# Flow stage of a two-stage sequence block: head sums with heads on partitions, x1 statistics a step later

## The chip, the cores and the metric

One core of a Trainium2 chip runs the whole program. The metric is the device time of one execution in microseconds, as the median of several runs. Everything is float32; the two large projections and the feed-forward matmuls use the float32r format on split operands.

## The reference, cut to what matters

The input x is 2 sequences of 2048 tokens, 256 wide. The program computes x + flow_attention(layernorm(x)) and adds a two-layer feed-forward/local-attention network of the layernormed result. The change concerns flow attention alone, with H = 16 heads of 16 features:

```
q = sigmoid(x @ Wq + bq); k = sigmoid(x @ Wk + bk); v = x @ Wv + bv
sink_incoming    = n / sum_d (q + EPS) * (cumsum(k) + EPS)
source_outgoing  = n / sum_d (k + EPS) * (cumsum(q) + EPS)
conserved_sink   = sum_d (q + EPS) * (cumsum(k * source_outgoing) + EPS) / n
conserved_source = sum_d (k + EPS) * (cumsum(q * sink_incoming) + EPS) / n
cs  = exp(conserved_source); competition = cs / cumsum(cs) * n
out = causal_dot(q * sink_incoming / n, k, v * competition) * sigmoid(conserved_sink)
```

n is the position counted from 1. Each `sum_d` runs over the 16 features of a head: a head sum. Four of them are needed for every token and head.

## The kernel before, in words

`flow_block` (lines 154 to 829) is the first stage and `layers_block` the second; they run one after the other. The flow stage walks over 16 tiles of 128 tokens, both sequences together. `step(t)` works on three tiles at once: the front on tile t (layernorm, transposes, q, k and v, first scan, first head sums), the middle on v = t-1 (weighting, second scan, second head sums) and the back on u = t-2 (scores, values, output projection, x1). Steps 0, 1, 16 and 17 are partial. Each engine has its own written order of instructions (one `step` function per engine: TensorE line 402, ScalarE 531, VectorE 668, GpSimd 795), and semaphores, one per product, tie them. Nothing plans or reorders: an instruction that waits holds up all that follow it on its engine.

q and k lie transposed, features on partitions and tokens along the free axis, in four groups g (q low, q high, k low, k high), so `prod` is [128 features, 4 groups, 2 sequences, 128 tokens].

- TensorE: `hT_stage` (300) transposes the normed input; `scores` (351) makes the score blocks of four heads at a time; `rT_stage` (334) transposes `nums`, which holds the two scaled reciprocals and the factor `fac`; `cs_stage` (364, 366) sums `cs` cumulatively; `v_stage` (319); `kt_stage` (358); `spread_stage` (340) multiplies `rT` [48, 256] by a 0/1 table so that a head's number lies on each of its 16 feature partitions; `qk_stage` (308); `values` (373, 382); `state_stage` (389); `head_sums` (329): `prod` of one group is the stationary operand and the 0/1 table `head_sum` [128, 8] moves, so tokens come out on partitions; `wo_stage` (397).
- ScalarE: copies of `hT`, `rT` and `k_tok` out of PSUM, `fac_spread`, the sigmoids, `hn` (516, `apply_in`), `x_normed` (522, `apply_x1`), `qk_back`, `alloc` (575) and `cs` (580).
- VectorE: `mask_scores` (652), `rcs` (674) and `comp` (678), the input's statistics (612, 603, 606), `wtd` (684), the scans (627), `prod` (635), `vb` (704), `oT` (660), `cons` (725), `s_new` (731), `x1` (740) and its statistics (619), `recip` (748), `recip_n` (750), the copy `r_q` (752), `fac` (758) and `hT_low` (665).
- GpSimd: `vs` (802), the bias on x (808), `rstd_` (789, 791, 793) for both layernorms, `cs_sum` (815) and `state` (819).

The first loads are issued by SP (x, ident, biases, tables, then further x) and ScalarE (weights). Six small loads count up one semaphore, `in_const`; `plain` waits for all of them. ScalarE calls it ahead of its first `hT` copy (line 538).

## Time and profile before

| | us |
|---|---|
| median of 3 runs (lowest, highest) | 1816.21 (1813.7, 1817.29) |
| the profiled execution | 1823.09 |
| its span, first to last instruction | 1821.2 |
| mean granted TensorE clock | 0.962 of 2.4 GHz |

All rows come from the profiled execution, so a sum over rows is made against 1823.09. The flow stage takes the first 407 us of the span. A timeline row gives start, busy time, engine, line and operands; successive starts on one engine show what an instruction costs the queue, since it begins before the one ahead has quite ended. Idle time is in brackets, with what ended it.

### The profile page before, as it was taken

How to read it: one execution, taken by the hardware profiler on the slowest of the kernel's cores; microseconds unless marked ns; L12 is line 12 of the kernel's file. 1: busy time of each engine (PE TensorE's matmuls, PEld its weight loads, DVE VectorE, ACT ScalarE, POOL GpSimd, SP SyncE). 2: the span in 40 equal slices, each digit the busy share in tenths (PEclk: the TensorE clock that was granted, in tenths of full speed). 3: DMA queues.
4: the chain of work that ended last, by engine and by line, in shares of the span. 5: the costliest groups of instructions: out<-in, count | busy, mean ns of one | idle time of the engine just before them, and what ended most of it. 6: DMA issues, size and time to landing. Idle time of an engine off the chain costs nothing.

```text
span 1821.2 us, 37589 instructions
## 1 busy us (share of the span) xinstructions
PE 1708.6 (94%) x14010; PEld 1475.5 (81%) x14010; DVE 1390.0 (76%) x3575; ACT 1020.7 (56%) x2317; POOL 653.9 (36%) x735
## 2 busy tenths in 40 slices
PE   5999999976999999999999999999999999999986
PEld 4888888855888888888888888888888888888876
DVE  4798989864787777777777787777777777777771
ACT  2444444432566656666566665655566665666661
POOL 1233333231333343333333344344434334444332
PEclk8899999977999999999999999999999999999996
DMA  5100000001001000000000001001000000000000
GB/s 175 58 13 13 13 13 13 13 24 43 20 4 39 4 4 5 4 5 4 4 6 4 4 5 50 20 15 50 16 22 16 16 16 16 16 17 16 22 15 25
DMA packets 44246, 38.21 MB, mean 21 GB/s; under 512 B 11272, under 2 KB 42096, under 8 KB 44064
## 3 DMA queue, kind: packets, MB, share of 16 engines
q1 hardware_dynamic: 42976, 34.75, 6.1%
q8 instruction: 112, 1.84, 0.4%
q10 hardware_dynamic: 1088, 1.05, 0.2%
q14 instruction: 70, 0.57, 0.1%
HBM read 23.21 MB, written 8.39 MB: 17 GB/s over the span
## 4 chain that ended last, share of the span: by engine, by line
PE 40%; DVE 20%; DMA 8%; issue 6%; ACT 2%; POOL 1%; DVEq 0%; POOLq 0%; SPq 0%; ACTq 0%
PE psum L1203 13%; PE psum L1124 9%; DMA hs<-x 8%; PE psum L1179 7%; PE psum L1186 4%; DVE r_wide L1603 4%; PE psum L1150 3%; PE psum L1164 2%; DVE probs L1580 2%; DVE t L1539 2%; DVE t L1540 1%; DVE kT L1568 1%; DVE hn L1635 1%; DVE x L1657 1%; POOL rstd L1785 1%
## 5 line engine op out<-in xcount | busy, mean ns | idle before, releaser
L1396 ACT ACTIVATE probs<-probs,nmax,rn 128x256 f32<-128x256 f32 x512 | 300.7, 589 | 130.1 <-DVE nmax L1588 130.1
L1124 PE MATMUL psum<-wqkv,hT 128*128 128x512 f32 x1152 | 303.2, 409 | 14.6 <-ACT sq L1371 9.2
L1766 POOL TENSOR_TENSOR rn<-ss,mhalf 128x8 f32<-128x8 f32 x64 | 133.6, 2088 | 450.1 <-DVE ss L1553 450.1
L1203 PE MATMUL psum<-h2T,w 128*128 128x256 f32 (+1 forms) x2112 | 285.8, 289 | 1.4 <-DVE h2T L1640 1.4
L1203 PEld LDWEIGHTS psum<-h2T,w 128*128 128x128 f32 (+1 forms) x2112 | 262.0, 189 | 8.7 <-issue 5.3
L1124 PEld LDWEIGHTS psum<-wqkv,hT 128*128 128x128 f32 x1152 | 210.1, 191 | 72.6 <-issue 25.9
L1580 DVE CUSTOM_DVE_ANT_0 probs<-psum,mask 128x256 f32<-128x256 f32 x512 | 195.6, 419 | 40.2 <-PE psum L1150 40.1
L1796 POOL TENSOR_TENSOR hid<-gate,hid 128x256 fp32r<-128x256 f32 x192 | 146.1, 761 | 170.0 <-ACT hid L1430 167.5
L1424 ACT ACTIVATE gate<-psum,b 128x256 f32<-128x256 f32 x192 | 91.3, 475 | 178.6 <-PE psum L1203 175.1
L1646 DVE SCALAR_TENSOR_TENSOR gate<-psum,b,gate 128x256 f32<-128x256 f32 x192 | 92.5, 482 | 121.7 <-ACT gate L1424 121.5
L1216 PE MATMUL psum<-w,hid 128*128 128x256 f32 (+2 forms) x1088 | 155.2, 293 | 2.8 <-POOL hid L1796 2.8
L1216 PEld LDWEIGHTS psum<-w,hid 128*128 128x128 f32 (+2 forms) x1088 | 136.5, 191 | 25.6 <-issue 13.3
L1157 PE MATMUL psum<-ident,probs 128*128 128x128 f32 x1024 | 131.7, 281 | 16.7 <-ACT probs L1396 16.7
L1150 PE MATMUL psum<-kT,qT 64*128 64x256 f32 x1024 | 132.3, 398 | 11.4 <-DVE kT L1568 11.4
L1157 PEld LDWEIGHTS psum<-ident,probs 128*128 128x128 f32 x1024 | 116.1, 144 | 30.8 <-ACT probs L1396 22.7
L1150 PEld LDWEIGHTS psum<-kT,qT 64*128 64x128 f32 x1024 | 102.2, 192 | 32.5 <-issue 25.2
L1179 PE MATMUL psum<-probsT,v 128*64 128x128 f32 x2048 | 127.6, 278 | 0.8 <-ACT r_spread L1411 0.8
L1186 PE MATMUL psum<-wo,oT 128*128 128x256 f32 x512 | 126.3, 390 | 1.9 <-DVE oT L1613 1.8
L1179 PEld LDWEIGHTS psum<-probsT,v 128*64 128x64 f32 x2048 | 112.1, 138 | 17.9 <-issue 16.8
L1382 ACT COPY qT<-psum 128x512 f32<-128x512 f32 x64 | 37.5, 587 | 130.8 <-PE psum L1140 127.6
L1186 PEld LDWEIGHTS psum<-wo,oT 128*128 128x128 f32 x512 | 93.1, 192 | 17.9 <-DVE oT L1613 6.2
L1767 POOL TENSOR_TENSOR rn<-ss,mhalf 128x8 f32<-128x8 f32 x64 | 105.1, 1642 | 0.0
(158 smaller groups left out, 3334.3 us busy)
## 6 DMA issues: line engine op xcount, KB each, us to landing
raw<-in_wqkv SPq DMA_DIRECT2D x3, 1536.0 KB, 7.4
x<-in_x SPq DMA_DIRECT2D x32, 128.0 KB, 2.1
x_scratch<-f_x SPq DMA_DIRECT2D x16, 256.0 KB, 2.1
x1t<-x_scratch SPq DMA_DIRECT2D x16, 256.0 KB, 4.0
out<-x SPq DMA_DIRECT2D x16, 256.0 KB, 2.1
hs<-x SPq DMA_DIRECT2D x64, 63.5 KB
raw<-in_w SPq DMA_DIRECT2D x6, 640.0 KB, 5.5
tab<-in_tables SPq DMA_DIRECT2D x1, 2048.0 KB, 11.7
```

The costliest lines, as they stand in the source:

```text
L1124: mm = nc.tensor.matmul(psum[:, bank, :], hT[:, b, a, c, 1 - c:1 - c + P], wqkv[:, m, c, j * INNER:(j + 1) * INNER], start=(n == 0), stop= ...
L1150: mm = nc.tensor.matmul(psum[:, n // 2, (n % 2) * 256:(n % 2 + 1) * 256], qT[r:r + DH, h // 2, :], kT[r:r + DH, b, h // 2], start=True, st ...
L1157: mm = nc.tensor.transpose(psum[:, n // 4, (n % 4) * P:(n % 4 + 1) * P], probs[:, n // 2, n % 2, :], ident[:])
L1179: mm = nc.tensor.matmul(psum[r:r + DH, bank, c * P:(c + 1) * P], v[:, b, s, h * DH:(h + 1) * DH], probsT[:, n // 4, (n % 4) * P:(n % 4 + 1 ...
L1186: mm = nc.tensor.matmul(psum[:, bank, 0:D], oT[:, c, :], wo[:, c, :], start=(c == 0), stop=(c == INNER // P - 1))
L1203: mm = nc.tensor.matmul(psum[0:n, UP_BANK[r], g * 256:(g + 1) * 256], w1[:, m, c, f0:f0 + n], h2T[:, a, c, :], start=(k == 0), stop=(k == 5))
L1216: mm = nc.tensor.matmul(psum[:, 4, b * D:(b + 1) * D], hid[0:n, a, f, b * P:(b + 1) * P], w2[0:n, m, f * D:(f + 1) * D], start=(f == 0 and ...
L1396: a = nc.scalar.activation(one, one, ACT.Exp, bias=nmax[:, h:h + 1], scale=rn[:, b, h:h + 1], accum_out=psm[:, h:h + 1])
L1580: a = nc.vector.tensor_tensor_reduce(probs[:, n].rearrange("p s j -> p (s j)"), psum[:, n // 2, (n % 2) * 256:(n % 2 + 1) * 256], mask[:, ...
L1766: nc.gpsimd.tensor_tensor(rn[:, b, HEADS:2 * HEADS], ss[:, b, HEADS:2 * HEADS], mhalf[:, 0:HEADS], ALU.pow).then_inc(rnorm_k, 1)
L1767: nc.gpsimd.tensor_tensor(rn[:, b, 0:HEADS], ss[:, b, 0:HEADS], mhalf[:, 0:HEADS], ALU.pow).then_inc(rnorm_q, 1)
L1796: nc.gpsimd.tensor_tensor(out, gate[0:n, r % 3, :], hid[0:n, 0, r, :].bitcast(F32), ALU.subtract).then_inc(hid_low, 1)
```

## The change

`head_sums` is replaced. In `row_sums` the table `head_rows` [128, 32] for one sequence is stationary and `prod` moves, 128 tokens wide; group g writes PSUM partitions 32g to 32g+31, of which 16 carry 2 sequences x 8 heads. All first head sums are made so; of the second ones the q half is, and the k half keeps the old form. The reciprocals, `recip_n`, `cons_q`, `alloc` and `fac` then have heads on partitions and tokens along the free axis, so `rT_stage`, its ScalarE copy and `r_q` go. The spread takes the new [128, 4, 2, 128] table against `recip_n` or `fac`, one sequence at a time. The factors n and 1/n come from a new table `crow` [128, 128 + 16 + 2048]. On VectorE `rcs` and `comp` move ahead of the mask of sequence 0 (both masks stay on VectorE), the x1 statistics move from the end of a step to the next step, behind that mask, and `hT_low` goes ahead of `fac`. The variance's epsilon is added on GpSimd. ScalarE's `apply_x1` moves behind the sigmoids and `apply_in`. `raw` now shares the memory of `st`, and NCONST and NRESET rise to 8 and 9 loads and resets.

```diff
+def head_rows():
+    f = np.arange(P)
+    j = np.arange(RG)
+    out = [(j[None, :] // (P // FD) % B == b) & (j[None, :] % (P // FD) == f[:, None] // FD) for b in range(B)]
+    return np.stack(out, axis=1).astype(np.float32)
...
+    out = np.zeros((P, 2 * DC, B, P), np.float32)
+    for g in range(2 * DC):
+        for b in range(B):
             for f in range(P):
-                out[a * FH + c * (P // FD) + f // FD, a * DC + c, f] = 1
+                out[g * RG + b * (P // FD) + f // FD, g, b, f] = 1
     return out
...
+def count_rows(nt):
+    n = np.arange(P, dtype=np.float32) + 1
+    first = np.broadcast_to(np.arange(nt, dtype=np.float32)[None, :] * P, (P, nt))
+    inv = 1 / (np.arange(nt * P, dtype=np.float32) + 1)
+    return np.concatenate([np.broadcast_to(n, (P, P)), first, np.broadcast_to(inv, (P, nt * P))], axis=1).astype(np.float32)
...
+            sp.dma_start(rows_of[:], w["head_rows"]).then_inc(n, 16)
+            sp.dma_start(crow[:], w["count_rows"]).then_inc(n, 16)
...
-            def head_sums(t, i, bank, ready, made):
-                pe.wait_ge(S[ready], t + 1)
+            def row_sums(i, groups, bank):
...
                 for b in range(B):
-                    for g in range(2 * DC):
-                        n = (b * 2 * DC + g) * G
-                        mm = nc.tensor.matmul(psum[:, bank, n:n + G], prod[:, i, g, b, :], head_sum, start=True, stop=True)
-                mm.then_inc(S[made], 1)
-            def rT_stage():
+                    for g in groups:
+                        mm = nc.tensor.matmul(psum[g * RG:(g + 1) * RG, bank, 0:P], rows_of[:, b, :], prod[:, i, g, b, :],
+                                              start=(b == 0), stop=(b == B - 1), skip_group_check=True)
+                return mm
+            def sums1(t):
+                pe.wait_ge(S["prod1"], t + 1)
+                row_sums(0, range(2 * DC), 4).then_inc(S["sums1"], 1)
+            def sums2(t):
+                pe.wait_ge(S["prod2"], t + 1)
+                row_sums(1, range(DC), 0)
                 for b in range(B):
-                    mm = nc.tensor.transpose(psum[0:3 * FH, 4, b * P:(b + 1) * P], nums[:, b].rearrange("p a h -> p (a h)"), ident[:])
-                mm.then_inc(S["rT_ps"], 1)
...
-                for g in groups:
-                    bank = 4 + g // 2 if g < 2 * DC else 7
-                    mm = nc.tensor.matmul(psum[:, bank, (g % 2) * NP:(g % 2 + 1) * NP], spread[:, g, :],
-                                          rT[:].rearrange("p b n -> p (b n)"), start=True, stop=True)
-                mm.then_inc(S[made], 1)
+                    for c in range(DC):
+                        n = P + (b * DC + c) * G
+                        mm = nc.tensor.matmul(psum[:, 0, n:n + G], prod[:, 1, DC + c, b, :], head_sum, start=True, stop=True)
+                mm.then_inc(S["sums2"], 1)
+            def spread_stage():
+                for g in range(2 * DC):
+                    for b in range(B):
+                        n = (g % 2) * NP + b * P
+                        mm = nc.tensor.matmul(psum[:, 4 + g // 2, n:n + P], spread[:, g, b, :], recip_n[:], start=True, stop=True)
+                mm.then_inc(S["spread_ps"], 1)
+            def fac_stage():
+                for c in range(DC):
+                    for b in range(B):
+                        n = c * NP + b * P
+                        mm = nc.tensor.matmul(psum[:, 7, n:n + P], spread[:, c, b, :], fac[:], start=True, stop=True)
+                mm.then_inc(S["fac_ps"], 1)
...
+                    pe.wait_ge(S["cons_q_done"], u + 1)
+                    pe.wait_ge(S["cons_k_done"], u + 1)
...
-                if middle:
-                    pe.wait_ge(S["recip_n1"], v + 1)
                 if back:
-                    pe.wait_ge(S["fac_done"], u + 1)
...
-                if middle or back:
-                    rT_stage()
-                if back:
...
+                    pe.wait_ge(S["recip_n1"], v + 1)
...
                         pe.wait_ge(S["rcs_done"], u + 1)
-                if middle or back:
...
+                    spread_stage()
...
+                    pe.wait_ge(S["fac_done"], u + 1)
...
-                    spread_stage(range(2 * DC, 3 * DC), "fac_ps")
+                    fac_stage()
...
-                    head_sums(v, 1, 0, "prod2", "sums2")
+                    sums2(v)
...
-                    head_sums(t, 0, 4, "prod1", "sums1")
+                    sums1(t)
...
-                if middle or back:
-                    act.wait_ge(S["rT_ps"], t)
-                    nc.scalar.copy(rT[:].rearrange("p b n -> p (b n)"), psum[0:3 * FH, 4, 0:NP]).then_inc(S["rT_kept"], 1)
...
-                    if u >= 1:
-                        apply_x1(u - 1)
...
+                if u >= 1:
+                    apply_x1(u - 1)
...
-                    nc.scalar.activation(alloc[:], cons[:, 0], ACT.Sigmoid).then_inc(S["alloc_done"], 1)
...
+                    nc.scalar.activation(alloc[:], cons_q[:], ACT.Sigmoid).then_inc(S["alloc_done"], 1)
...
+                    act.wait_ge(S["cons_k_done"], v + 1)
...
-                    nc.scalar.activation(cs[:], cons[:, 1], ACT.Exp).then_inc(S["cs_done"], 1)
+                    nc.scalar.activation(cs[:], cons_k[:], ACT.Exp).then_inc(S["cs_done"], 1)
...
-                dve.wait_ge(S["mv_" + tag], t + 1)
-                nc.vector.tensor_scalar(ve[:, i], mv[:, i, :, 1], LN_EPS, None, ALU.add).then_inc(S["ve_" + tag], 1)
...
-                    mask_scores(u, 0)
                     dve.wait_ge(S["cs_cum"], u + 1)
...
+                if back:
+                    mask_scores(u, 0)
+                if u >= 1:
+                    norm_x1(u - 1)
...
+                    nc.vector.tensor_tensor(cons_q[:], psum[0:2 * RG, 0, 0:P], inv_n[0:2 * RG, bass.ds(v * P, P)], ALU.mult).then_inc(S["cons_q_done"], 1)
+                    if back:
                         dve.wait_ge(S["cs_done"], v)
-                    nc.vector.tensor_scalar(cons[:].rearrange("p a b h -> p b a h"), psum[:, 0, 0:2 * B * FH].rearrange("p (b a h) -> p b a h", b=B, a=2),
...
+                    nc.vector.tensor_scalar(cons_k[:].rearrange("p b h -> p (b h)"), psum[:, 0, P:P + B * FH],
...
-                if back:
-                    norm_x1(u)
...
+                    nc.vector.reciprocal(recip[:, t % 2], psum[:, 4, 0:P]).then_inc(S["recip1"], 1)
...
                     if middle:
...
-                    nc.vector.reciprocal(recip[:].rearrange("p b a h -> p (b a h)"), psum[:, 4, 0:2 * B * FH]).then_inc(S["recip1"], 1)
...
-                    nc.vector.tensor_scalar(recip_n.rearrange("p b a h -> p b (a h)"), recip[:].rearrange("p b a h -> p b (a h)"),
-                                            count[:, 0, bass.ds(t, 1)], None, ALU.mult).then_inc(S["recip_n1"], 1)
-                    nc.vector.tensor_copy(r_q[:, t % 2], recip[:, :, 0, :]).then_inc(S["rq_kept"], 1)
+                        dve.wait_ge(S["spread_ps"], v + 1)
+                    nc.vector.scalar_tensor_tensor(recip_n[:], n_row, n_first[:, bass.ds(t, 1)], recip[:, t % 2], ALU.add, ALU.mult).then_inc(S["recip_n1"], 1)
+                if more:
+                    low(t + 1)
...
-                    nc.vector.tensor_tensor(fac, alloc[:], r_q[:, v % 2], ALU.mult).then_inc(S["fac_done"], 1)
...
+                    if back:
+                        dve.wait_ge(S["fac_ps"], u + 1)
+                    nc.vector.tensor_tensor(fac[0:2 * RG], alloc[:], recip[0:2 * RG, v % 2], ALU.mult).then_inc(S["fac_done"], 1)
...
+            norm_x1(nt - 1)
...
+                pool.wait_ge(S["mv_" + tag], t + 1)
+                nc.gpsimd.tensor_tensor(ve[:, i], mv[:, i, :, 1], eps[:], ALU.add).then_inc(S["ve_" + tag], 1)
...
+                if u >= 1:
+                    rstd_("x1", 1, u - 1)
...
-                    rstd_("x1", 1, u)
...
+            rstd_("x1", 1, nt - 1)
```

## Rows read from the trace of the kernel before

**Rows 1.** The page, part 1: busy us of each engine, share of the span.

```profile
PE 1708.6 (94%) x14010; PEld 1475.5 (81%) x14010; DVE 1390.0 (76%) x3575; ACT 1020.7 (56%) x2317; POOL 653.9 (36%) x735
```

**Rows 2.** Waits, 74 to 361 us: us in total, times, longest.

```profile
DVE f_wtd L684 <- PE f_psum L340: 13.0, 13, 2.9
...
DVE f_st L652 <- PE f_psum L351: 5.8, 4, 1.5
```

**Rows 3.** Timeline of VectorE, one step: start us, busy us, what.

```profile
202.74 0.43 DVE L660 TENSOR_TENSOR f_oT<-f_psum,f_fac_spread 128x256 f32<-128x256 f32 x1 [0.39 <-PE f_psum L382]
...
206.76 0.28 DVE L725 TENSOR_SCALAR f_cons<-f_psum,f_count 128x64 f32<-128x64 f32 x1
...
207.55 0.68 DVE L740 TENSOR_TENSOR f_x<-f_psum,x 128x512 f32<-128x512 f32 x1
208.27 0.76 DVE L619 BATCH_NORM_STATS2 f_stats<-f_x 128x6 f32<-128x256 f32 x2
...
209.34 0.17 DVE L606 TENSOR_SCALAR f_ve<-f_mv 128x2 f32<-128x2 f32 x1
209.42 0.56 DVE L748 RECIPROCAL f_recip<-f_psum 128x64 f32<-128x64 f32 x1
210.01 0.26 DVE L750 TENSOR_SCALAR f_nums<-f_recip,f_count 128x64 f32<-128x64 f32 x1
...
210.97 2.28 DVE L652 TENSOR_TENSOR f_st<-f_psum,f_consts 128x2048 f32<-128x2048 f32 x1
213.17 0.35 DVE L674 RECIPROCAL f_rcs<-f_psum 128x32 f32<-128x32 f32 x1
...
215.61 1.23 DVE L684 TENSOR_TENSOR f_wtd<-f_psum,f_qk 128x1024 f32<-128x1024 f32 x1 [0.65 <-PE f_psum L340]
...
224.24 0.42 DVE L660 TENSOR_TENSOR f_oT<-f_psum,f_fac_spread 128x256 f32<-128x256 f32 x1 [0.38 <-PE f_psum L382]
```

**Rows 4.** Timeline of TensorE, the same step.

```profile
201.49 1.08 PE L382 MATMUL f_psum<-f_st,f_vs 128*32 128x128 f32 x32
202.50 1.16 PE L389 MATMUL f_psum<-f_vs,f_k_tok 128*128 128x128 f32 x8
203.50 1.85 PE L329 MATMUL f_psum<-f_consts,f_prod 128*128 128x8 f32 x16
205.20 1.97 PE L397 MATMUL f_psum<-f_wo,f_oT 128*128 128x256 f32 x8
...
213.62 2.83 PE L340 MATMUL f_psum<-f_rT,f_spread 48*128 48x256 f32 x12 [0.32 <-issue]
```

**Rows 5.** Timeline of VectorE: line 740 thirteen steps apart.

```profile
74.38 0.68 DVE L740 TENSOR_TENSOR f_x<-f_psum,x 128x512 f32<-128x512 f32 x1
...
363.65 0.68 DVE L740 TENSOR_TENSOR f_x<-f_psum,x 128x512 f32<-128x512 f32 x1
```

**Rows 6.** First and last of seven windows; third number from the end: granted clock.

```profile
105.00:108.40 3.40, 3.40 (x28) 3.02 (x21) 2.73 (x3) 1.67 (x2) 2.62 (x4) 0.50 0.00 0
...
343.90:347.30 3.40, 3.22 (x16) 3.20 (x17) 3.37 (x5) 0.37 (x1) 0.14 (x1) 0.51 0.01 3
```

**Rows 7.** Timeline of TensorE: the first head sums.

```profile
23.69 3.55 PE L329 MATMUL f_psum<-f_consts,f_prod 128*128 128x8 f32 x16 [5.56 <-DVE f_prod L635]
```

**Rows 8.** Timeline of ScalarE: its first copy of hT.

```profile
10.16 0.59 ACT L538 CAST f_hT<-f_psum 128x512 fp32r<-128x512 f32 x1 [1.12 <-DMA f_spread<-in_head_spread]
```

**Rows 9.** Windows: the last two numbers are DMA share and GB/s.

```profile
2.00:10.00 8.00, 1.09 (x4) 0.71 (x4) 3.22 (x9) 4.12 (x6) 1.84 (x4) 1.00 0.95 269
42.00:50.00 8.00, 4.22 (x23) 4.13 (x23) 4.02 (x6) 4.69 (x9) 0.00 (x0) 0.60 1.06 370
```

**Rows 10.** Timeline of GpSimd, the same step as rows 3.

```profile
217.18 2.07 POOL L793 TENSOR_TENSOR f_off<-f_zero,f_mr 128x2 f32<-128x2 f32 x1
```

**Rows 11.** Timeline of TensorE at half clock: values, step 16.

```profile
374.44 1.22 PE L373 MATMUL f_psum<-f_qk_back,f_state 128*128 128x128 f32 x4
375.59 1.94 PE L382 MATMUL f_psum<-f_st,f_vs 128*32 128x128 f32 x32
```

More of the change, by code:

```diff
@@ L34 @@
 FD = D // FH
+RG = 32
 FLOW_EPS = 1e-6
@@ L78, in flow_masks @@
     return np.concatenate([tri, head_sum, block, odd, np.ones((P, P), np.float32)], axis=1)
+def head_rows():
[3 more added lines that the diff above has]
+    return np.stack(out, axis=1).astype(np.float32)
 def head_spread():
-    out = np.zeros((3 * FH, 3 * DC, P), np.float32)
-    for a in range(3):
-        for c in range(DC):
+    out = np.zeros((P, 2 * DC, B, P), np.float32)
+    for g in range(2 * DC):
+        for b in range(B):
             for f in range(P):
-                out[a * FH + c * (P // FD) + f // FD, a * DC + c, f] = 1
+                out[g * RG + b * (P // FD) + f // FD, g, b, f] = 1
     return out
+def count_rows(nt):
[3 more added lines that the diff above has]
+    return np.concatenate([np.broadcast_to(n, (P, P)), first, np.broadcast_to(inv, (P, nt * P))], axis=1).astype(np.float32)
 def counts(nt):
@@ L185, in flow_block @@
         ones = consts[:, 2 * P + G + 1:3 * P + G + 1]
-        spread = sb("spread", [3 * FH, 3 * DC, P])
+        spread = sb("spread", [P, 2 * DC, B, P])
+        rows_of = sb("rows_of", [P, B, RG])
+        crow = sb("crow", [P, P + nt + nt * P])
+        n_row = crow[:, 0:P]
+        n_first = crow[:, P:P + nt]
+        inv_n = crow[:, P + nt:P + nt + nt * P]
         count = sb("count", [P, 2, nt])
@@ L196, in flow_block @@
         zero = sb("zero", [P, B])
+        eps = sb("eps", [P, B])
         hn = sb("hn", [P, B, D])
@@ L205, in flow_block @@
         prod = sb("prod", [P, 2, 2 * DC, B, P])
-        recip = sb("recip", [P, B, 2, FH])
-        nums = sb("nums", [P, B, 3, FH])
-        recip_n = nums[:, :, 0:2, :]
-        fac = nums[:, :, 2, :]
-        rT = sb("rT", [3 * FH, B, P])
-        r_q = sb("r_q", [P, 2, B, FH])
-        cons = sb("cons", [P, 2, B, FH])
-        alloc = sb("alloc", [P, B, FH])
+        recip = sb("recip", [P, 2, P])
+        recip_n = sb("recip_n", [P, P])
+        fac = sb("fac", [P, P])
+        cons_q = sb("cons_q", [2 * RG, P])
+        cons_k = sb("cons_k", [P, B, FH])
+        alloc = sb("alloc", [2 * RG, P])
         fac_spread = sb("fac_spread", [P, DC, B, P])
@@ L224, in flow_block @@
         st = sb("st", [P, B, 4, 512])
+        raw = st[:, 0].rearrange("p r n -> p (r n)")[:, 0:DC * 3 * D].rearrange("p (c n) -> p c n", c=DC)
         s_new = sb("s_new", [P, B, D])
@@ L251, in flow_block @@
         block = ctx.enter_context(nc.Block())
-        NCONST = 16 * 6
-        NRESET = 8
+        NCONST = 16 * 8
+        NRESET = 9
         def plain(eng):
@@ L778, in _ @@
             nc.gpsimd.memset(vs[:], 0.0).then_inc(S["reset"], 1)
-            nc.gpsimd.memset(nums[:], 0.0).then_inc(S["reset"], 1)
+            nc.gpsimd.memset(fac[:], 0.0).then_inc(S["reset"], 1)
             nc.gpsimd.memset(zero[:], 0.0).then_inc(S["reset"], 1)
+            nc.gpsimd.memset(eps[:], LN_EPS).then_inc(S["reset"], 1)
             nc.gpsimd.memset(cs_sum[:], 0.0).then_inc(S["cs_added"], 1)
@@ L1888 @@
         "counts": counts(n // P),
+        "head_rows": head_rows(),
+        "count_rows": count_rows(n // P),
     }
```

23 lines of the change are left out of this document (6 added, 17 removed).

## Prediction, before the changed kernel was run

> **What bounds the kernel now.** I read the page first. Its engine totals put TensorE first, at 94% of the span [rows 1], but they average over two stages: the change touches only the flow stage, the first 407 us of 1821. So the next view was the waits inside that stage [rows 2]: from 74 to 361 us VectorE waits 13.0 us, 13 times, for the spreading matmuls, and 5.8 us, 4 times, for the score matmuls. Then one step's timeline, engine by engine [rows 3, 4]. A step is 21.50 us there: the second `oT` product starts at 202.74 and the next one at 224.24. VectorE stands still for 0.65 us (before `wtd`) and 0.38 us (before `oT`) of it, TensorE for some 0.6 us. Both are nearly full, so what counts is the loop that ties them. Read it backwards: `oT` at 224.24 waits for the values, the last of an unbroken TensorE run that was released by `wtd` (215.61); `wtd` waits for the spread, which starts at 213.62 with an idle 0.32 ahead of it; and that waits for `rcs` on VectorE (213.17 to 213.52), which stands behind the 2.20 us mask. From the mask back to `oT` at 202.74 VectorE runs without a gap. So the step is 12.87 us from `oT` to `wtd` plus 8.63 from `wtd` to the next `oT`, and the first part holds a wait on TensorE that exists only because `rcs` comes late.
>
> A second thing sets the stage. The x1 additions at 74.38 and 363.65 are 13 steps apart [rows 5]: 289.27 us, 22.25 a step and not 21.50. The granted clock explains it: seven stretches of about 3.4 us, the first at 105.0 and the last at 343.9, stand at 0.50 to 0.51 of the 2.4 GHz level, so at 1.2 GHz [rows 6], though TensorE is shown busy nearly throughout. They cost 289.27 - 13 x 21.50 = 9.8 us, 1.40 each; the 1.46 us waits for scores are that. Ahead of each lies one of two pieces of the step: the eight-column sums of `prod` with transposes and 16-row scores, or the 48-row spread and the idle ahead of it.
>
> **The change part by part.** (1) Sums of step t. Now 8 matmuls in 16 instructions with 8 columns moving, line 329, 1.85 us busy [rows 4]. New: also 16 instructions, 128x32 weights against 128 columns, going round four column tiles. The line 382 row is exactly that shape: 32 in 1.01 us (201.49 to 202.50), 0.032 each. So 0.54, a gain of 1.3 us on TensorE. Bounds: 0.5, and 16 x 0.125 = 2.0 if the tiles did not overlap, at the pitch of line 389 (8 in 1.00 us). I take the row of the same shape. (2) Sums of step t-1: 8 instructions over two tiles, 8 x 0.064 = 0.5, and 8 of the old kind, 0.9: 1.4, a gain of 0.4. (3) `rT_stage` goes: its transposes with the idle ahead of them, half a microsecond, and ScalarE's copy. (4) The spread: twelve instructions of 256 columns, 2.83, become 24 of 128 columns at 0.125, 3.0: 0.2 dearer; the first sixteen, for which `wtd` waits, take 2.0 against 1.85. TensorE's own work so falls from 20.9 to some 19.2 us a step.
>
> The Trainium skill has a rule against this: by "TensorEngine Tiling (Array Packing)", Key Properties, a change of tiling mode, as against a change of tile, first drains TensorE. The two new column-tiled groups bring four such changes a step. The values stage changes modes the same way now, and its cost is inside the 1.0 us a batch of its rows; even 0.1 us a change would fall on TensorE's slack, so the sum stays as it is by both.
>
> (5) VectorE, between `oT` and `wtd`. The two `ve` additions go to GpSimd. At 209.34 to 209.42 one takes 0.08 and the wait for `mv` ahead of it 0.11, so 2 x 0.19 = -0.38. The x1 statistics no longer follow the addition that they read: 207.55 to 208.27 is 0.72 where 0.60 would do, -0.12. `recip` grows from 64 to 128 columns: 347 ns for 32 and 558 for 64 [rows 3] give 6.6 ns a column, so 0.98 us, +0.42; bounds 0 and +0.56 (twice the row). `recip_n` with 128 columns instead of 64, +0.09; the `r_q` copy goes, -0.08; `fac` 128 columns instead of 32, +0.08; `cons` becomes two instructions, +0.17 (one is 0.19 now, start to start). Together +0.18, bounds -0.3 and +0.5. (6) `rcs` and `comp` go ahead of the mask. `rcs` needs the cumulative sum on TensorE. After the values come state 1.0, sums 1.4, wo 1.8, sums 0.55, `hT` 0.6, scores 1.0 and the cumulative sum 0.4 (starts of rows 4, with (1) and (2)): 6.75, about 7.0 once landed, and VectorE arrives at 7.7. (7) So the spread no longer waits for `rcs`. What is late next is `hT_low`: VectorE finishes it 7.6 us after `oT`, then v 1.5, transposes 0.55, spread 2.0 with 0.2 of latency: 11.95. VectorE's own work gets it to `wtd` at 12.22 + 0.18 = 12.40. The wait is covered with 0.45 to spare, and the step is 12.40 + 8.63 = 21.03, 0.47 less than now. The second part, `wtd` to `oT`, holds nothing that changes. Over 13 steps -6.1; bounds -0.1 and -0.9 a step, so -1 to -11.
>
> (8) The later x1 normalisation. GpSimd gets two small additions (0.2 us each) and does the x1 chain after the input's. Its last little operation takes 2.07 us instead of 0.20 when it falls under VectorE's scan [rows 10]. The chain then ends near 17.6 us after `oT`, ScalarE takes it up at 20, and its result is wanted by the x1 addition at 26: covered by 5 us. By "GPSIMD Engine Reference", Specifications, the trace is no accident: GpSimd contends with VectorE instructions that read two operands from SBUF. With either reading the 5 us stay. ScalarE's `qk_back` copy comes 1.1 us later and is wanted only 3 us after its end.
>
> (9) The clock. The 8-column sums, the emptiest piece, are replaced by columns at full width, and the spread reads 128 rows instead of 48. Against that TensorE gets a new idle of 0.9 us ahead of v and 0.3 ahead of qk. No row shows the balance. Bounds: no dip, -9.8, and one a step, 13 x 1.40 - 9.8 = +8.4. I take four instead of seven, -4.2, because the idle that comes is smaller than the 1.85 us of 8-column work that goes.
>
> (10) Loads ahead of the first step. The spread table grows from 144 to 512 KB, a 32 KB table and one of 128 x 2192 floats, 1096 KB, come in: 1496 KB more, 1.53 MB, all counted by `in_const`. ScalarE's first `hT` copy already waits for that semaphore, until 10.16 [rows 8]. From 2 to 10 us the queues move 269 GB/s at 0.95 busy; later, with big transfers, 370 [rows 9]. So 5.7 or 4.1 us later; some of the x and bias transfers that now finish in the same time fall behind the tables, which takes up to 1.4 off. I take +4.5, bounds +2.7 and +5.7. Nothing hides it, since all of step 0 stands behind this copy. (11) In the fill steps TensorE is at 1.2 GHz and everything waits for it: the first sums take 3.55 us [rows 7]. The column-tiled row at that clock is 32 in 1.87 [rows 11], so 0.9 for 16: -2.5 in each of steps 0 and 1; the spread is 0.2 to 0.9 dearer at 0.29 for 128 columns against 0.40 or more for 256. Together -4.8. (12) The last steps: at t = 16 the spread now waits for `rcs` as well, and without input statistics the two steps at the end gain 0.4 and 1.2; against that the first mask of the last step now stands behind `rcs` and `comp`, +0.6, and the last x1 chain has one more GpSimd operation, +0.3: -0.7.
>
> The sum: -6.1 - 4.2 + 4.5 - 4.8 - 0.7 = -11.3 us. The profiled execution took 1823.09 us (span 1821.2), 6.9 above the median of the runs, 1816.21; it becomes 1811.8, and the median 1804.9. **I predict 1805 us.**
>
> **The rivals.** *The tables arrive late and the dips stay* at seven: -6.1 + 5.7 - 4.8 - 0.7 = -5.9, 1810. For it: the copy has no slack now. Against it: the large transfers ran at 370 GB/s. *The clock falls once a step*, because TensorE now stands idle 0.9 us ahead of v_stage, next to thin work: its place is between the cumulative sum and v. A dip there makes 128-column instructions, of which there are now more, take 0.29 instead of 0.125 [rows 4, 11]; I price it at 1.7 us: 13 x 1.7 - 9.8 = +12.3, and with the rest (-7.1) +5.2: 1821.4, slower. It decides from about ten dips in 13 steps. For it: the dips already come with TensorE shown busy. Against it: six of 13 steps escape a dip now, beside wider stretches of nearly empty work. *The column tiles don't overlap*: the sums take 2.0 instead of 0.54, `recip` waits a microsecond, the step is 22.0 and the fill gains nothing: +6.5 + 4.5 + 1, 1828. Against it stands the row of the same shape. *The loop doesn't give*: GpSimd, ScalarE or a dearer reciprocal keeps the step near 21.4, with five dips: -1.3 - 2.8 - 1.0 = -5.1 and late tables, 1812 to 1816, no measurable change.
>
> **How the numbers follow.** Forecast 0.58 (1798 to 1810), tables and seven dips 0.18, loop doesn't give 0.12, clock once a step 0.08, tiles 0.04. The measurement can tell about 0.2% from no change, 3.6 us. Faster is the forecast, most of the second case and a little of the fourth: 0.79; within 0.2% 0.12; slower 0.09. The range 1797 to 1815 takes in no dips at all with the loop's better bound below and the late tables above, and leaves out the slower cases and a part of the fourth.
>
> **What the profile after would show.** The step in stretches at full clock: 21.0 (21.5 or more: point 7 wrong). No wait of `wtd` for the spread. `recip` 0.98 us. The sums of step t: 16 instructions within 0.6 us. ScalarE's first `hT` copy at 14.7 instead of 10.16. The number of half-clock stretches between 74 and 361 us: four; ten or more would make the forecast wrong in sign. The second stage from 407 us on should be the same length; if it moves by over 2 us, the phase of the clock has moved it, and the sum above says nothing of that.

## The result and the profile after

| us | before | after |
|---|---|---|
| median of 4 runs each, same chip | 1816.75 (1813.7 to 1822.71) | 1798.82 (1797.39 to 1799.64) |
| the profiled execution | 1823.09 | 1799.64 |
| its span | 1821.2 | 1797.9 |
| mean granted TensorE clock | 0.962 | 0.973 |

The ratio of the two is 0.9887, 95% interval [0.9862, 0.9912]: faster by 1.1%. On the 1816.21 of the forecast that is 1795.7; I had said 1805 with a range from 1797. The direction is right, the gain (18 us by the medians, 20.5 by the ratio) is well above the 11.3 I had worked out, and by the ratio the time lies just under the range.

The gain is found again in the first stage. VectorE's x1 additions, thirteen steps apart, answer to [rows 5] (start, busy, engine, line, operands):

```profile
72.23 0.67 DVE L776 TENSOR_TENSOR f_x<-f_psum,x 128x512 f32<-128x512 f32 x1
...
341.72 0.67 DVE L776 TENSOR_TENSOR f_x<-f_psum,x 128x512 f32<-128x512 f32 x1
```

These are 269.49 us, where it was 289.27. With them and the last x1 addition (402.67 before, 379.83 after) the difference of the spans, 23.3 us, comes apart:

| us | forecast | measured |
|---|---|---|
| loop, 13 steps at full clock | -6.1 | -10.0 (21.50 to 20.73 a step) |
| half-clock stretches in those steps | -4.2 (7 to 4) | -9.8 (7 to 0) |
| fill and tables, up to 72.23 | -0.3 | -2.15 |
| last steps | -0.7 | -0.9 |
| second stage | 0 | -0.5 |

The profiled execution of the kernel before had seven stretches and was slower than all four that the median is taken from, so its loss to stretches is probably above the usual one, which no trace shows: by the medians the gain is 17.9, by the two profiled executions 23.45.

VectorE in one step, which answers to [rows 3]:

```profile
191.81 0.42 DVE L692 TENSOR_TENSOR f_oT<-f_psum,f_fac_spread 128x256 f32<-128x256 f32 x1 [0.38 <-PE f_psum L425]
...
195.83 0.28 DVE L758 TENSOR_TENSOR f_cons_q<-f_psum,f_crow 64x128 f32<-64x128 f32 x1
...
197.38 0.94 DVE L779 RECIPROCAL f_recip<-f_psum 128x128 f32<-128x128 f32 x1
198.36 0.35 DVE L784 SCALAR_TENSOR_TENSOR f_recip_n<-f_crow,f_recip 128x128 f32<-128x128 f32 x1
198.63 0.68 DVE L697 TENSOR_TENSOR f_hT<-f_psum,f_hT 128x512 fp32r<-128x512 f32 x1
...
202.17 0.74 DVE L651 BATCH_NORM_STATS2 f_stats<-f_x 128x6 f32<-128x256 f32 x2
...
204.03 1.19 DVE L718 TENSOR_TENSOR f_wtd<-f_psum,f_qk 128x1024 f32<-128x1024 f32 x1
...
212.54 0.42 DVE L692 TENSOR_TENSOR f_oT<-f_psum,f_fac_spread 128x256 f32<-128x256 f32 x1 [0.38 <-PE f_psum L425]
```

From `oT` to `wtd` it is now 12.22 us without a wait, and 8.51 from there to the next `oT`. `wtd` waited 13 times for the spread and now does so once, for 0.2 us. The waits view between 72 and 342 us, which answers to [rows 2], has these two waits left that recur in the loop (us in total, times, longest):

```profile
PE f_psum L335 <- DVE f_wtd L718: 5.0, 12, 0.7
DVE f_oT L692 <- PE f_psum L425: 4.8, 13, 0.4
```

TensorE in the same step, which answers to [rows 4]:

```profile
192.66 0.63 PE L356 MATMUL f_psum<-f_prod,f_rows_of 128*32 128x128 f32 x8
193.22 1.06 PE L370 MATMUL f_psum<-f_consts,f_prod 128*128 128x8 f32 x8
...
196.04 0.64 PE L356 MATMUL f_psum<-f_prod,f_rows_of 128*32 128x128 f32 x16
196.61 0.66 PE L327 MATMUL f_psum<-ident,f_hn 128*128 128x128 f32 x4
...
199.46 1.66 PE L346 MATMUL f_psum<-f_wqkv,f_hT 128*128 128x256 f32 x12 [0.53 <-DVE f_hT L697]
...
205.28 1.70 PE L335 MATMUL f_psum<-f_hT,f_wqkv 128*128 128x256 f32 x12 [0.39 <-DVE f_wtd L718]
```

The sixteen column-tiled sums take 0.57 us of the queue instead of 1.7 (196.04 to 196.61). TensorE now stands idle in two places, 0.53 us ahead of v and 0.39 ahead of q and k.

The windows view over 75 to 361 us says how the clock stood (us; busy time and instructions of TensorE, weight load, VectorE, ScalarE, GpSimd; granted clock; DMA share; GB/s). First the kernel before, then the kernel after:

```profile
75.00:361.00 286.00, 281.19 (x3179) 249.01 (x3178) 257.45 (x432) 132.15 (x231) 94.26 (x127) 0.96 0.04 14
```

```profile
75.00:361.00 286.00, 270.44 (x3488) 235.06 (x3488) 272.79 (x429) 132.69 (x227) 111.91 (x160) 0.99 0.04 14
```

TensorE is shown busy for 10.8 us less in the same stretch, and its clock is higher. The half-clock windows of [rows 6] have no counterpart in the thirteen steps of the kernel after.

### The profile page after: what moved, and what is told of

Read it like the earlier page. It is cut to its first block, busy times and chain, and to the rows that moved or that the text cites. A ratio compares the mean times of both kernels' runs of the same rounds, so it can differ in the third digit from the quotient of the medians.

```text
span 1797.9 us, 37905 instructions
## 1 busy us (share of the span) xinstructions
PE 1670.8 (93%) x14168; PEld 1437.6 (80%) x14168; DVE 1389.5 (77%) x3543; ACT 1013.2 (56%) x2300; POOL 665.9 (37%) x768
## 4 chain that ended last, share of the span: by engine, by line
PE 41%; DVE 20%; DMA 8%; issue 6%; ACT 2%; POOL 1%; DVEq 0%; POOLq 0%; SPq 0%; ACTq 0%
PE psum L1241 13%; PE psum L1162 9%; DMA hs<-x 8%; PE psum L1217 7%; PE psum L1224 4%; DVE r_wide L1641 4%; PE psum L1188 3%; DVE probs L1618 2%; PE psum L1202 2%; DVE t L1577 2%; DVE t L1578 1%; DVE kT L1606 1%; DVE hn L1673 1%; DVE x L1695 1%; POOL rstd L1823 1%
## 5 line engine op out<-in xcount | busy, mean ns | idle before, releaser
L1195 PEld LDWEIGHTS psum<-ident,probs 128*128 128x128 f32 x1024 | 116.4, 144 | 30.7 <-ACT probs L1434 22.7
```

Of the source, the lines that this page charges most:

```text
L1195: mm = nc.tensor.transpose(psum[:, n // 4, (n % 4) * P:(n % 4 + 1) * P], probs[:, n // 2, n % 2, :], ident[:])
```

## The experiments

Twelve kernels were run. "Step" is the distance between two x1 additions where the clock is full, "stretches" counts the half-clock ones among the thirteen steps of the profiled execution, and each ratio is against runs of the kernel before on the same chip in the same session (medians there 1819.14, 1819.01 and 1818.6; for the kernel after, the 1816.75 above). Of every kernel one execution has a trace, so each count of stretches is that of one execution, while the ratios rest on 4 to 10. A stretch is 3.4 us long where nothing else is said.

| kernel | step | stretches | median | ratio |
|---|---|---|---|---|
| before | 21.50 | 7 | see above | 1 |
| before, sums move 64 columns | 21.50 | 2 | 1818.53 | 0.9985 [0.9965, 1.0005] |
| before, spread reads 128 rows | 21.50 | 3, one of 6.8 us | 1815.8 | 0.9967 [0.9948, 0.9987] |
| before, both of these | 21.50 | 0 | 1812.1 | 0.9952 [0.9933, 0.9971] |
| before, `rcs` and `comp` ahead of the mask | 21.13 | 4 | 1816.99 | 0.9974 [0.9945, 1.0003] |
| the same and x1 statistics later | 21.98 | 8 | 1834.47 | 1.0075 [1.0049, 1.01] |
| after | 20.73 | 0 | 1798.82 | 0.9887 [0.9862, 0.9912] |
| after, spread reads 64 rows | 20.70 | 0 | 1798.64 | 0.988 [0.985, 0.9909] |
| after, mask first again | 21.07 | 0 | 1804.41 | 0.9908 [0.9877, 0.9939] |
| after, x1 statistics in their own step | 21.30 | 6 | 1814.63 | 0.9968 [0.9954, 0.9983] |
| the same, idle filled with matmuls | 21.23 | 0 | 1806.1 | 0.9925 [0.9899, 0.9951] |
| after, tables loaded late | 20.70 | 0 | 1790.61 | 0.9835 [0.9805, 0.9865] |
| after, scores early | 20.26 | 0 | 1792.17 | 0.9847 [0.9818, 0.9876] |
| after, both of these | 20.26 | 0 | 1789.17 | 0.9827 [0.9791, 0.9863] |

### Which thin work brings the clock down

Three kernels put nothing but padding into the kernel before. In the first, the head sums move 64 columns instead of 8, of which 8 are used.

```diff
-  n = (b * 2 * DC + g) * G
-  mm = nc.tensor.matmul(psum[:, bank, n:n + G], prod[:, i, g, b, :], head_sum, start=True, stop=True)
+  n = (b * 2 * DC + g) * 64
+  mm = nc.tensor.matmul(psum[:, bank, n:n + 64], prod[:, i, g, b, :], consts[:, P:P + 64], start=True, stop=True)
```

> The kernel before, but each of the head-sum matmuls moves 64 columns of the constants instead of 8 (the 56 others are not read), so the same 16 instructions stream eight times as many columns at the same count of weight loads. Theory (the 8-column sums are what goes ahead of the other three stretches): step unchanged at 21.50 us, stretches 4 instead of 7, about 4 us less. Rival (columns play no part, only rows or idle time): 6 or 7 stretches, no change.

Measured: step 21.50 as before, two stretches where the theory had said four, both right behind the spread. The traced execution was among the faster of its ten (mean clock 0.969, the ten from 0.962 to 0.970), and by the ratio, 0.9985 with an interval that includes 1, no gain is shown. Windows around the first of them:

```profile
187.50:190.90 3.40, 3.08 (x18) 2.30 (x16) 2.64 (x9) 1.59 (x4) 2.62 (x3) 0.98 0.00 0
190.90:194.30 3.40, 3.40 (x27) 3.17 (x28) 2.91 (x3) 1.85 (x2) 2.80 (x4) 0.52 0.02 5
```

Its spread had begun at 188.01 after an idle 0.32. In the second kernel the spread table and `rT` are padded with zeros from 48 to 128 rows; the transposes that make `rT` and ScalarE's copy of it grow with them.

```diff
-    out = np.zeros((3 * FH, 3 * DC, P), np.float32)
+    out = np.zeros((P, 3 * DC, P), np.float32)
...
-        nums = sb("nums", [P, B, 3, FH])
-        rT = sb("rT", [3 * FH, B, P])
+        nums = sb("nums", [P, B, P // FH, FH])
+        rT = sb("rT", [P, B, P])
```

> The kernel before, but nums, rT and the spread table are padded with zeros from 48 to 128 rows: the same twelve spread instructions, with all 128 rows read instead of 48; the table is 384 KB instead of 144 KB, which puts the start some 0.9 us later. Theory (thin rows in the spread are what goes ahead of four of the seven half-clock stretches): step unchanged at 21.50 us at full clock, stretches 3 instead of 7, mean clock up from 0.962, about 4 to 5 us less in all. Rival (rows play no part): 6 or 7 stretches, +1 us.

Measured: step 21.50, three stretches, from about 203, 292 and 336 us on, all some 3 to 4 us after an x1 addition, which is behind the eight-column sums, the transposes and the 16-row scores. None begins behind the spread, but the first is twice as long as the others, 6.8 us, and runs on under its step's spread: that step took 24.08 us. The third has both edits.

> Both paddings in the kernel before: 128 rows in the spread and 64 columns in the head sums. Theory: no half-clock stretch between 74 and 361 us, all steps 21.50 us, so 9.8 us less in the profiled run of 1823, less the 0.9 of the larger table: about 1809 to 1814. Rival (the idle time that the change took from the loop ended the stretches, not the fuller matmuls): stretches stay at 4 or more.

Measured: no stretch in thirteen steps, all 21.50, 279.87 us together. In these traces each padding leaves no stretch that begins at its own place, and both together leave none, while no instruction leaves the step. That both together raise the clock does not rest on one trace: the ten executions had a mean clock of 0.970 to 0.976, the 31 of the kernel before 0.955 to 0.969. It isn't quite even, though: the ten lie in two groups, 1806.2 to 1809.5 at a mean clock of 0.974 to 0.976 and 1814.7 to 1816.0 at 0.970, and only one of the first group has a trace. Where the second group loses its time is not known.

For the new arithmetic the rows can be tried the other way: the spread and `fac` read 64 of the 128 rows.

```diff
-  ... spread[:, g, b, :], recip_n[:], ...
+  ... spread[64 * (g // 2):64 * (g // 2) + 64, g, b, :], recip_n[64 * (g // 2):64 * (g // 2) + 64], ...
```

> The changed kernel, but each spread and fac matmul reads only the 64 rows in which its group lies, not 128; same count, same columns. Theory (the full rows of the spread keep the clock up): half-clock stretches come back between 72 and 342 us, one to four of them, behind the spread; 1 to 5 us more. Rival (the new column-tiled sums and the shorter idle alone keep it up): none, same time. The step at full clock stays 20.73 us in either.

Measured: 1798.64, step 20.70, no stretch. The theory that the change needs its 128-row spread for the clock falls. In the new step half the rows are enough.

### The order of rcs, comp and the mask

In the kernel before, `rcs` and `comp` are put ahead of the mask of sequence 0, and nothing else is done.

```diff
-                    mask_scores(u, 0)
                     dve.wait_ge(S["cs_cum"], u + 1)
                     nc.vector.reciprocal(rcs[:] ...
                     nc.vector.scalar_tensor_tensor(comp[:] ...
+                    mask_scores(u, 0)
```

> The kernel before with one edit: rcs and comp ahead of the mask of sequence 0 on VectorE. Theory 1 (the order of rcs frees the loop; what is left is TensorE's own queue): the spread no longer waits for rcs, but rT still waits for fac, so a step at full clock is 21.50 - 0.32 = 21.2 us, and the half-clock stretches between 74 and 361 us stay (5 to 7): about 1812 us. Rival (the order is the whole loop gain of the change): a step of 20.7 us, 1806 us. Second rival (the order gives nothing): 21.5.

Measured: step 21.13, 0.37 less, four stretches. So the wait of TensorE that the prediction saw is real and worth 0.37 a step by itself, though the time, 1816.99, is not shown to differ from the kernel before (0.9974, up to 1.0003).

This trace says more about the clock than the order was tried for. Ahead of the spread, which still reads 48 rows, TensorE no longer idles 0.32 us, and no stretch begins behind the spread. All four begin behind the sums, at 99.5, 164.4, 229.2 and 294.1 us, where no idle is shown. So at the spread the thin rows brought stretches only with the idle ahead of them, and at the sums the thin work brought them without one, as far as one execution tells. Why every third step has one and the two like it between have none, is not shown.

Now the reverse, the kernel after with the mask first:

> The changed kernel with one part undone: the mask of sequence 0 again ahead of rcs and comp. Theory (with TensorE's part shortened, the order has stopped to matter): rcs ends 2.2 us later, at 10.17 us after the second oT product, so the spread starts 0.66 us later than now and is through at 12.2, just when VectorE arrives: a step of 20.7 to 20.8 us, total within 1.5 us of the changed kernel. Rival (the order is what frees the loop): 21.3 to 21.5 us a step, 8 to 11 us more.

Measured: 1804.41, step 21.07, 0.34 more. TensorE in that step:

```profile
201.38 2.02 PE L377 MATMUL f_psum<-f_recip_n,f_spread 128*128 128x128 f32 x16 [0.56 <-DVE f_rcs L706]
203.24 1.06 PE L384 MATMUL f_psum<-f_fac,f_spread 128*128 128x128 f32 x8
204.22 0.50 PE L394 MATMUL f_psum<-f_qk_back 16*128 16x128 f32 x8
204.55 0.40 PE L394 MATMUL f_psum<-f_q_odd,f_qk_back 32*128 32x128 f32 x8
204.88 1.71 PE L335 MATMUL f_psum<-f_hT,f_wqkv 128*128 128x256 f32 x12
```

The spread waits 0.56 us for `rcs`, and from there to q and k TensorE runs unbroken: q and k begin at 204.88, 0.2 after `wtd` (203.44, 1.23 long) is done, because the spread of `fac` and the scores stand in front. The second part of the step is then 8.70 us long, not 8.51. The order costs time through that queue, 0.15 us in the first part of the step and 0.19 in the second; the measured 21.07 lies between the theory's step and the rival's, so neither had the size.

### The x1 statistics

In the kernel after, the x1 statistics return to the end of their own step, with GpSimd's chain.

```diff
-                if u >= 1:
-                    norm_x1(u - 1)
...
+                    norm_x1(u)
```

> The changed kernel with the x1 statistics back in the step of their x1, ahead of the reciprocal, and the GpSimd chain back at the end of its step. Theory (hT_low is what is late next): recip, recip_n and hT_low come 1.07 us later, v and the spread after them, the spread is through at 12.6 us after oT where VectorE arrives at 12.3: a step of 21.1 us, +5 us in all. Rival (VectorE's sum alone sets the step, and that is the same): 20.8 us, +1.5 us for the one wait of 0.12 us.

Measured: 1814.63, so nearly 16 us of the gain are gone, three times what the theory said. The step is 21.30 at full clock (21.1 expected), and six stretches are back, which neither theory had. TensorE, in a step at full clock and in one with a stretch:

```profile
163.34 1.67 PE L346 MATMUL f_psum<-f_wqkv,f_hT 128*128 128x256 f32 x12 [1.57 <-DVE f_hT L697]
...
184.96 2.55 PE L346 MATMUL f_psum<-f_wqkv,f_hT 128*128 128x256 f32 x12 [1.64 <-DVE f_hT L697]
```

The statistics hold up `hT_low`, so TensorE, through with its sums early, idles 1.57 us ahead of v, after sums, transposes and scores. All six stretches begin 0.4 to 1.5 us behind the start of v. Is it the idle that does it? The next kernel is this one with six matmuls of 128 columns on constants put into that idle; they write where `wo_stage` writes later, and nothing reads them.

```diff
+                    if back:
+                        for _ in range(6):
+                            nc.tensor.matmul(psum[:, 6, 0:P], tri, ident[:], start=True, stop=True)
                     v_stage()
```

> The changed kernel with the x1 statistics back in their own step (as in the run with six half-clock stretches and 1.57 us of TensorE idle ahead of v), and in that idle stretch six more 128-column matmuls of constants (twelve instructions, about 1.5 us) into a bank that v overwrites. Theory (TensorE standing idle between the cumulative sum and v brings the half-clock stretches): the step stays 21.30 us at full clock, the stretches between 71 and 358 us fall from 6 to 0 or 1, and the total from 1814.6 to about 1805. Rival (they come from another place, or from the longer step meeting the clock's rhythm): 4 or more stay, and the total is the same or more.

Measured: 1806.1, no stretch. The median falls by 8.5 us. The step did not get shorter to speak of (21.23), while the thirteen steps took 276.34 us instead of 286.86: of these 10.5 us all but 0.9 are the clock. The idle is gone:

```profile
179.72 0.39 PE L409 MATMUL f_psum<-f_cs_sum,f_consts 128*128 128x32 f32 x2
179.94 1.58 PE L474 MATMUL f_psum<-ident,f_consts 128*128 128x128 f32 x12
181.66 1.69 PE L346 MATMUL f_psum<-f_wqkv,f_hT 128*128 128x256 f32 x12
```

Useless work in an idle of the engine made the kernel faster. The Trainium skill, "TensorE: Matmul & The Clock Gate", section "A second HAM failure mode: psum-queue depth-cycling", tells of a kernel in which frequent micro-idles between groups of matmuls made the clock go back and forth between its two levels. The traces agree here, with 1.57 us of idle in each step and six stretches, none once it is filled. The idle was not needed everywhere: with `rcs` first in the kernel before, four stretches came where no idle is shown.

The last kernel here asks whether the later statistics help without the new arithmetic: the kernel before, with `rcs` and `comp` first and the x1 statistics a step later.

```diff
                 if back:
                     mask_scores(u, 0)
+                if u >= 1:
+                    norm_x1(u - 1)
...
-                    norm_x1(u)
```

> The kernel before with the two moves of the change and none of its new arithmetic: rcs and comp ahead of the mask, the x1 statistics (with their GpSimd and ScalarE parts) a step later. Theory (the moves free the loop up to TensorE's own 20.9 us of queue; the new sums are needed to go lower): fac and so rT come 1.1 us earlier, TensorE runs without a gap, a step of 20.9 us at full clock; half-clock stretches stay, 3 to 7, since the 8-column sums and the thin spread stay: 1808 to 1812. Rival (the moves are the whole gain): 20.7 us, no stretches, 1800.

Measured: 1834.47, slower than the kernel before by 0.75%, against what both theories had expected. VectorE shows why:

```profile
326.91 0.68 DVE L740 TENSOR_TENSOR f_x<-f_psum,x 128x512 f32<-128x512 f32 x1
328.26 0.56 DVE L746 RECIPROCAL f_recip<-f_psum 128x64 f32<-128x64 f32 x1 [0.67 <-PE f_psum L329]
...
330.55 0.36 DVE L671 RECIPROCAL f_rcs<-f_psum 128x32 f32<-128x32 f32 x1 [0.49 <-PE f_psum L366]
```

The x1 statistics had stood where VectorE would otherwise wait for the old sums, which take 1.1 us longer than the new ones. Taken away, they leave 1.16 us of waiting, and their 1.0 us are then paid again behind the mask. `wtd` comes late, TensorE idles 0.97 us for it ahead of q and k, and that is where seven of the eight stretches begin:

```profile
313.39 2.42 PE L308 MATMUL f_psum<-f_hT,f_wqkv 128*128 128x256 f32 x12 [0.97 <-DVE f_wtd L684]
```

```profile
311.00:314.40 3.40, 2.43 (x27) 1.88 (x26) 3.30 (x8) 1.87 (x2) 1.96 (x4) 0.95 0.01 2
314.40:317.80 3.40, 3.40 (x28) 2.95 (x28) 2.27 (x3) 0.00 (x0) 2.43 (x4) 0.55 0.00 0
```

The four kernels that all have `rcs` and `comp` first make a square (step, stretches); "new sums" stands for all of the change but the later statistics, so for the new spread, the tables and the earlier `hT_low` too:

| | x1 statistics in their own step | a step later |
|---|---|---|
| old sums | 21.13, 4 | 21.98, 8 |
| new sums | 21.30, 6 | 20.73, 0 |

At full clock neither half of the change gains anything alone: the new sums cost 0.17 us a step, the later statistics 0.85, and together they gain 0.40. The ratios, stretches and all, are to be read against the square's first corner, `rcs` and `comp` ahead of the mask, which stands at 0.9974. The new sums alone come to 0.9968, no difference that shows; the later statistics alone to 1.0075, 1.0% behind it; both together to 0.9887, 0.9% ahead.

### The loads, and a shorter loop

The spread table and `crow` are loaded behind x of step 1, with a semaphore of their own, waited for at their first use.

```diff
-            sp.dma_start(spread[:], w["head_spread"]).then_inc(n, 16)
-            sp.dma_start(crow[:], w["count_rows"]).then_inc(n, 16)
...
             load_x(1)
+            sp.dma_start(spread[:], w["head_spread"]).then_inc(S["in_tables"], 16)
+            sp.dma_start(crow[:], w["count_rows"]).then_inc(S["in_tables"], 16)
```

> The changed kernel, but the spread table and the row of counts are loaded behind the x tile of step 1 and have a semaphore of their own, awaited only ahead of recip_n in step 0 and of the spread in step 1. Theory (nothing hid the tables): ScalarE's first hT copy at about 9.9 us instead of 14.31, all that follows 4.4 us earlier: 4 us less, 1795. Rival (the fill is bound by TensorE at half clock, whose stretches stay where they are in time): less than 1.5 us gained.

Measured: 1790.61. ScalarE's first `hT` copy, which answers to [rows 8], first in the kernel after and then here:

```profile
14.31 0.59 ACT L574 CAST f_hT<-f_psum 128x512 fp32r<-128x512 f32 x1 [4.86 <-DMA f_crow<-in_count_rows]
```

```profile
10.38 0.58 ACT L576 CAST f_hT<-f_psum 128x512 fp32r<-128x512 f32 x1 [0.82 <-PE f_psum L327]
```

The 3.93 us are all gained: the last x1 addition moves from 379.83 to 375.07, 4.76 earlier. The median fell by 8.2, twice what the theory said. What came behind that addition was shorter too, 1411.4 against 1418.1 us, in an execution with a mean clock of 0.975 against 0.973. Its code is the same; the half-clock stretches at its two ends fell otherwise, and this part of the gain isn't shown to come from the loads.

The other idea comes from the 0.39 us in which TensorE waits for `wtd` ahead of q and k. The scores that stood between the q and the k matmuls are moved in front of both.

```diff
                     scores(1, 0)
+                    scores(1, 1)
...
                     qk_stage(0)
-                if back:
-                    scores(1, 1)
                     qk_stage(1)
```

> The changed kernel with the second half of the scores of sequence 1 ahead of the first q, k matmuls instead of between them. TensorE waits 0.39 us there for wtd, and the eight matmuls take 0.44. Theory (the loop is VectorE from oT to wtd and then TensorE's run from wtd to the values): 0.6 us leave that run, VectorE then never waits for the values and its own sum binds: a step of 20.3 to 20.4 us instead of 20.73, 5 us less, 1794. Rival (VectorE already binds alone): no change.

Measured: 1792.17, step 20.26.

```profile
206.76 0.74 DVE L691 TENSOR_TENSOR f_oT<-f_psum,f_fac_spread 128x256 f32<-128x256 f32 x2
...
219.57 1.22 DVE L717 TENSOR_TENSOR f_wtd<-f_psum,f_qk 128x1024 f32<-128x1024 f32 x1 [0.18 <-issue]
```

`oT` no longer waits for the values. VectorE is what bounds the step now: in thirteen steps it shows only three waits, of 0.2 us each, one of them in this step. The last kernel has both edits.

> Tables late and scores early together. If the gains are of different stages they add: 1790.6 - 5 = 1785 to 1787. Rival (the smaller load of TensorE brings half-clock stretches back): 1790 or more, with stretches in the steady steps.

Measured: 1789.17 (1786.61 to 1793.14). Its last x1 addition comes at 368.78, 6.3 us earlier than with the late tables alone, but what came behind it took 1422.5 us, in an execution with a mean clock of 0.968, and gave it back. The steady steps have no stretch, so the rival's mechanism is not seen, but the sum of the two gains, 1785 to 1787, isn't reached either. By the medians it beats the kernel after by 9.7 us, and by its ratio the kernel before by 1.7%; that it beats the late tables alone is not shown.

## Why the prediction was right or wrong

**What bounds the kernel** held: VectorE and TensorE nearly full, tied by one loop, and the clock as a second cost. But I read one queue wrongly. I took q and k in [rows 4] to be released by `wtd`. The kernel before has, ahead of them:

```profile
216.37 0.50 PE L351 MATMUL f_psum<-f_qk_back 16*128 16x128 f32 x8
216.69 0.40 PE L351 MATMUL f_psum<-f_q_odd,f_qk_back 32*128 32x128 f32 x8
217.03 1.68 PE L308 MATMUL f_psum<-f_hT,f_wqkv 128*128 128x256 f32 x12
```

`wtd` was done at 216.84, so it was the scores that let q and k go, 0.19 later. No idle is shown ahead of q and k, and that alone should have told me.

**(1) to (4), TensorE**, held: the sums of step t 0.57 us (0.54), of step t-1 1.47 (1.4), the sixteen of the spread 1.78 to the next row (2.0). The column tiles overlap, and with 0.57 us for sixteen there is no room for a dear change of mode. No run measures a change of mode by itself. The idle ahead of v is 0.53, not 0.9.

**(5) and (7), the loop's first part**, were mis-sized a little: 12.22 instead of 12.40, since the term (5) came out at zero and not +0.18. Most of that is the additions of `ve`: I took the second one's place, like the first's, at 0.19, and before `wtd` it was 0.30 (214.50 to 214.96, against 203.87 to 204.03 after). `recip` measured 0.98 with its gap, as forecast. The sum for the spread was added wrongly, too: its terms give 11.85 and not 11.95, and with the sixteen at 1.78 it was through earlier still, so `wtd` was covered with more to spare than the 0.45 stated.

**(7), the second part**, failed as put: "holds nothing that changes". With the spread no longer waiting for `rcs`, the scores behind it are through before `wtd` is, q and k follow `wtd` at once, and 8.63 became 8.51. The kernel with the mask first shows the old binding again, at 8.70. Together the loop gave 0.77 us a step and not 0.47, within the bounds of 0.1 to 0.9, or 3.9 us more than forecast over the thirteen steps.

**(8), GpSimd**, held to a few tenths. Its slow operation, which answers to [rows 10], and ScalarE's step behind it:

```profile
205.53 2.09 POOL L829 TENSOR_TENSOR f_off<-f_zero,f_mr 128x2 f32<-128x2 f32 x1
```

```profile
211.73 1.09 ACT L558 ACTIVATE x<-f_x,f_off,f_rstd 128x256 f32<-128x256 f32 x2
```

That operation belongs to the input's chain; the x1 chain behind it ends 17.3 us after `oT` (17.6 forecast), and ScalarE takes it up at 19.9; I had said 20.

**(9), the clock**, is the step that failed most: four stretches forecast, none found, 5.6 us. By the two profiled executions the gain was 23.45 us against 11.3; of these 12 us, 5.6 are here, 3.9 in the loop and 1.9 in the fill. The bound of -9.8 was what came. I had weighed new idle against thin work that goes, and halved. The runs show both to count and each by its place: padding the thin pieces of the old step took 7 to 0 without touching its idle, the old arithmetic with `rcs` first, and so without any idle of TensorE shown, still had four, and the new arithmetic had none with 0.53 and 0.39 us of idle but six with 1.57. So four out of seven rested on no row, and halving was a guess. What tells 0.53 from 1.57 in front of the same thin work is not settled by these runs, nor is what else than the two thin pieces could matter.

**(10) and (11), tables and fill**: the tables cost 4.15 us (+4.5 forecast), and the row of the first sums, which answers to [rows 7], shows the gain of step 0:

```profile
27.65 1.08 PE L356 MATMUL f_psum<-f_prod,f_rows_of 128*32 128x128 f32 x16 [5.56 <-DVE f_prod L667]
```

Here and in step 1 the distance from the start of the sums to the start of `recip` falls by 2.45 and 2.47 us (2.5 each forecast). From `recip` to `wtd`, with the spread in between, it took 1.0 and 0.6 more (0.2 to 0.9 forecast). What I had missed lies elsewhere: 1.5 us less between `wtd` and the first sums of step 1, and 1.3 less from the next `wtd` to the x1 addition. Before, TensorE was at 1.2 GHz for 30.7 us up to there, in four stretches; after, for 20.5 in two. In step 1 the 24 instructions of q and k took 4.62 us before and 3.11 after. It is the failing of step (9) again, in a place where I hadn't asked for it. **(12)** was -0.9 for -0.7.

**The rivals.** The tables came as forecast, no later. The clock did not fall once a step; but that rival's mechanism is real, an idle ahead of v next to thin work. With 1.57 us of it, in the kernel with the statistics in their own step, it brought stretches in six of thirteen steps, at 1.6 us each (1.7 priced). The loop gave more and not less. That a half of the change would be slower than the kernel before (1834.47) stood in none of the rivals.

## What to carry to other kernels

Moving work off a critical stretch pays only if the engine doesn't then stand waiting in that stretch: list, for the new order, what each instruction would wait for next, and try paired edits as a pair, since here, measured against the same kernel, one alone gained nothing that shows, the other alone lost 1.0%, and both together gained 0.9%. Read from the absence of an idle note that an instruction was held by its own queue, not by the semaphore you think of. And count half-clock stretches per step as a cost of their own, with their places: in the two profiled executions the stretches that went were worth 9.8 us, as much as the 10.0 that the change took out of the loop at full clock, and filling an idle of 1.57 us, even with useless work, gained 8.5 us.

## What the runs showed of the hardware

The granted clock of TensorE doesn't follow how busy the engine is shown. Over the same 286 us the kernel after with the x1 statistics in their own step, and then the one with the idle filled, stand beside the two windows above:

```profile
75.00:361.00 286.00, 266.05 (x3328) 233.35 (x3328) 263.83 (x411) 126.72 (x219) 93.28 (x151) 0.96 0.04 14
```

```profile
75.00:361.00 286.00, 281.31 (x3566) 246.58 (x3564) 272.95 (x420) 129.05 (x223) 108.28 (x155) 0.99 0.04 14
```

281.2 us of busy time went with 0.96 in the kernel before and 281.3 with 0.99 here; 270.4 with 0.99 and 266.1 with 0.96. A busy TensorE can be a slow one: v, 1.67 us at full clock, counts as 2.55 us busy where a stretch begins in it. Where the clock falls depends on what stands at each place of the step, as the experiments above show, and a stretch lengthened its step by 1.4 us on average in the kernel before and 1.6 in the one with the x1 statistics in their own step. The scatter of the times goes with the clock: of the 31 executions of the kernel before in one session, the fastest (1813.25 us) had a mean clock of 0.968 and the slowest (1832.13 us) 0.955.
